# Pairwise group scores: seven members by scaled weights instead of five, weights laid out hidden-unit first

### What is the reference?

```python
first = jnp.sum(first_embed[group][..., 0], axis=1)
v = person_embed[group]                      # 512 x 48 x 256
iu, ju = np.triu_indices(G, k=1)             # 1128 pairs
e = v[:, iu, :] * v[:, ju, :]
h = jax.nn.sigmoid(jnp.einsum('bpd,dh->bph', e, W1) + b1)
a = jax.nn.sigmoid(jnp.einsum('bph,ho->bpo', h, W2) + b2)[..., 0]
a_hat = jax.nn.softmax(a, axis=1)
second = jnp.einsum('bpd,bp,d->b', e, a_hat, p)
return jax.nn.sigmoid(first + second) * 2.0 - 1.0
```

### Which lines change?

XH goes from 5 to 7. The pairs that are multiplied out go from 21 rows of 43 to 20 rows of 41 (903 to 820 for each of four groups and two halves of the embedding), the bank from 452 to 410 columns, and the pairs by scaled weights from 225 to 308. VectorE's share is 15 or 16 rows in turn, where it was 16. The scaled weights of a block (224 persons, where it was 160) lie hidden unit first: ScalarE writes 224 neighbouring elements, and a weight load of TensorE reads 32 elements that lie 224 elements apart. In the first block VectorE makes the weights of the first two quads in two operations, and ScalarE the rest in three parts. The last quad's hidden units have a place of their own, and several small buffers of the start and the end lie inside large ones.

```diff
-    XH = 5
+    XH = 7
...
-    BANK = (RINGED + 1) // 2
+    BANK = RINGED // 2
...
-    ROWS_DVE = 16
-    ROWS_DVE_LAST = (15, 15, 15, 14)
+    ROWS_DVE = (15, 16, 15, 16, 15, 16, 15, 16)
+    ROWS_DVE_LAST = (15, 14, 14, 13)
...
-        scaled_w = scaled[:, :, :].rearrange("p b (c r h) -> p b c r h", c=CH, h=CT)
+        scaled_w = scaled[:, :, :].rearrange("p b (c h r) -> p b c r h", c=CH, h=CT)
...
-                dve.wait_ge(s_heads_copied, 1)
-                for h in range(1 + HID):
-                    last = nc.vector.tensor_scalar(scaled_w[:, 0, 0, :, h], heads[:, 0, 0, :], weights[:, 0, h:h + 1], None,
-                                                   ALU.mult)
-                last.then_inc(s_scaled0, 1)
+                dve.wait_ge(s_heads_copied, CH)
+                for c in range(CH):
+                    own = scaled_w[:, 0, c, :, 0:1 + HID].rearrange("p (a g) h -> p a g h", g=BG)[:, :, 0:OWN * QB, :]
+                    by = heads[:, 0, c, :].rearrange("p (a g) -> p a g", g=BG)[:, :, 0:OWN * QB]
+                    of = weights[:, c, 0:1 + HID]
+                    nc.vector.tensor_tensor(own, bass.AP(by.tensor, by.offset, list(by.ap) + [[0, 1 + HID]]),
+                                            bass.AP(of.tensor, of.offset, [of.ap[0], [0, XH], [0, OWN * QB], of.ap[1]]),
+                                            ALU.mult).then_inc(s_scaled0, 1)
...
-                        last = nc.scalar.activation(scaled_w[:, block % 2, c, :, h], heads[:, block % 2, c, :], ACT.Copy,
-                                                    scale=weights[:, c, h:h + 1])
+                        to = scaled_w[:, block % 2, c, :, h].rearrange("p (a g) -> p a g", g=BG)[:, :, g0:BG]
+                        by = heads[:, block % 2, c, :].rearrange("p (a g) -> p a g", g=BG)[:, :, g0:BG]
+                        last = nc.scalar.activation(to, by, ACT.Copy, scale=weights[:, c, h:h + 1])
...
+                    here = last_hidden if quad == QUADS - 1 else hidden[:, slot, :]
```

More of the change, by code:

```diff
@@ L69, in group_scores_program @@
     SCALINGS = CH * (1 + HID)
+    OWN = 2
+    FIRST_SCALINGS = (SCALINGS // 2, SCALINGS * 3 // 4, SCALINGS)
     ROWS_FIRST = -(-BANK // RN)
-    ROWS_DVE = 16
-    ROWS_DVE_LAST = (15, 15, 15, 14)
+    ROWS_DVE = (15, 16, 15, 16, 15, 16, 15, 16)
+    ROWS_DVE_LAST = (15, 14, 14, 13)
     GATE_STRIDE = CT // QB
@@ L82, in group_scores_program @@
     assert D == CH * P and PAIRS == SEGS * SEG and GT * P == OB * G and 2 * QB * G == 3 * P and 1 + HID <= CT
-    assert RN % 2 == 1 and RINGED + MEMBER == PAIRS and BANK <= 512 and MEMBER + P <= 512 and CH * HEAD_ROWS <= 512
+    assert RN % 2 == 1 and RINGED == 2 * BANK and RINGED + MEMBER == PAIRS and BANK <= 512 and MEMBER + P <= 512 and CH * HEAD_ROWS <= 512
     assert STEPS * STEP_B == B and TILE_ROWS == STEPS * 2 * GT and STEP * QUARTER == SEG and BLOCKS % 2 == 0
-    assert GATE_ROWS <= GATE_STRIDE and P < HEAD_ROWS <= 2 * P and 2 * FG * PAIRS <= CH * HEAD_ROWS * CT
-    assert ROWS_FIRST < min(ROWS_DVE_LAST) and ROWS_DVE < ROWS and FETCH_EARLY < QUADS - STEP
+    assert GATE_ROWS <= GATE_STRIDE and P < HEAD_ROWS <= 2 * P and 2 * FG * PAIRS + PAIRS + SEG + 2 * P <= CH * HEAD_ROWS * CT
+    assert ROWS_FIRST < min(ROWS_DVE + ROWS_DVE_LAST) and max(ROWS_DVE) < ROWS and FETCH_EARLY < QUADS - STEP
     def rows_dve(quad):
-        return ROWS_DVE if quad < QUADS - STEP else ROWS_DVE_LAST[quad % STEP]
+        return ROWS_DVE[quad % BLOCK] if quad < QUADS - STEP else ROWS_DVE_LAST[quad % STEP]
     def scalings_until(quad):
         block, at = divmod(quad, BLOCK)
-        begin = 2 if block == 0 else 0
+        begin = OWN if block == 0 else 0
         return 0 if at < begin else SCALINGS * (at + 1 - begin) // (BLOCK - begin)
@@ L134, in group_scores_program @@
         raw_rows = sb("raw_rows", [IH, 2, P], I32)
-        rows_in = sb("rows_in", [IH, 2, P])
-        rows_neg = sb("rows_neg", [IH, 2, P])
-        rows_of_persons = sb("rows_of_persons", [IH, 2, P])
         person_idx = sb("person_idx", [P, TILE_ROWS], I32)
@@ L143, in group_scores_program @@
         oct_of = sb("oct_of", [P, OCTS_BLOCK])
-        firsts_octs = sb("firsts_octs", [P, FG, OCTS_BLOCK])
         gathered = sb("gathered", [P, 2, GT, D + 2])
@@ L149, in group_scores_program @@
         pairs = sb("pairs", [P, 2, CH, QB, 2 * BANK])
+        rows_in, rows_neg, rows_of_persons = [pairs[0:IH, 1, 0, t, 0:2 * P].rearrange("n (h r) -> n h r", h=2)
+                                              for t in range(3)]
         scaled = sb("scaled", [P, 2, CH * HEAD_ROWS * CT])
-        scaled_w = scaled[:, :, :].rearrange("p b (c r h) -> p b c r h", c=CH, h=CT)
+        scaled_w = scaled[:, :, :].rearrange("p b (c h r) -> p b c r h", c=CH, h=CT)
         hidden = sb("hidden", [P, 2, MEMBER + 2 * BANK])
@@ L155, in group_scores_program @@
         all_gates = scaled[:, 0, FG * PAIRS:2 * FG * PAIRS].rearrange("p (g w) -> p g w", g=FG)
-        last_gates = sb("last_gates", [TAIL, SEG])
+        spare = 2 * FG * PAIRS
+        last_hidden = scaled[:, 0, spare:spare + PAIRS]
+        last_gates = scaled[0:TAIL, 0, spare + PAIRS:spare + PAIRS + SEG]
+        spare += PAIRS + SEG
+        firsts_octs = scaled[:, 0, spare:spare + FG * OCTS_BLOCK].rearrange("p (g o) -> p g o", g=FG)
+        result = scaled[0:FG, 0, spare + P:spare + 2 * P]
         last_sums = sb("last_sums", [TAIL, SEG])
@@ L161, in group_scores_program @@
         last_rden = sb("last_rden", [P, 1])
-        result = sb("result", [FG, P])
         members = psum("members", [P, 2, 512])
@@ L290, in _ @@
                     sp.dma_start(last_sums[CT * s + STEP - 1:CT * (s + 1):GATE_STRIDE, :],
-                                 hidden[0:P:CT, (QUADS - 1) % 2, s * SEG:(s + 1) * SEG]).then_inc(s_last_sums, 16)
+                                 last_hidden[0:P:CT, s * SEG:(s + 1) * SEG]).then_inc(s_last_sums, 16)
                 sp.wait_ge(s_res, 1)
@@ L335, in _ @@
                                         base=0, pattern=[[-1, P]], channel_multiplier=1).then_inc(s_ident, 1)
-                nc.gpsimd.memset(pairs[:, :, :, :, RINGED:2 * BANK], 0.0)
                 nc.gpsimd.memset(scaled_w[:, :, :, :, 1 + HID:CT], 0.0).then_inc(s_filled, 1)
@@ L556, in make_last_gates @@
                     q = quad % STEP
+                    here = last_hidden if quad == QUADS - 1 else hidden[:, quad % 2, :]
                     return nc.tensor.matmul(gates_of[CT * s:CT * (s + 1), 0:SEG], gate_w[:, q, :],
-                                            hidden[:, quad % 2, s * SEG:(s + 1) * SEG], start=(q == 0), stop=(q == STEP - 1))
+                                            here[:, s * SEG:(s + 1) * SEG], start=(q == 0), stop=(q == STEP - 1))
                 def gates_behind(quad):
@@ L608, in _ @@
                     make_scores(quad, 1).then_inc(s_score, 1)
-                    if at == 0:
+                    if quad == 0:
+                        pe.wait_ge(s_scaled0, CH)
+                    elif quad == OWN or at == 0:
                         pe.wait_ge(s_scaled, block + 1)
-                    if quad == 0:
-                        pe.wait_ge(s_scaled0, 1)
                     last = make_member_scores(quad)
@@ L658, in scale_weights @@
                 def scale_weights(block, first, until):
+                    g0 = 0 if block else OWN * QB
                     for i in range(first, until):
                         c, h = divmod(i, 1 + HID)
-                        last = nc.scalar.activation(scaled_w[:, block % 2, c, :, h], heads[:, block % 2, c, :], ACT.Copy,
-                                                    scale=weights[:, c, h:h + 1])
+                        to = scaled_w[:, block % 2, c, :, h].rearrange("p (a g) -> p a g", g=BG)[:, :, g0:BG]
+                        by = heads[:, block % 2, c, :].rearrange("p (a g) -> p a g", g=BG)[:, :, g0:BG]
+                        last = nc.scalar.activation(to, by, ACT.Copy, scale=weights[:, c, h:h + 1])
                         if i == SCALINGS - 1:
@@ L676, in _ @@
                 act.wait_ge(s_heads_copied, 2)
-                scale_weights(0, SCALINGS // 2, SCALINGS)
+                scale_weights(0, 0, FIRST_SCALINGS[0])
                 act.wait_ge(s_const_ready, 1)
@@ L684, in _ @@
                         ring_quad(quad + 2)
-                    if quad >= 2:
-                        act.wait_ge(s_sumout[slot], sums_out(quad - 2))
-                    by_ring = hidden[:, slot, MEMBER:MEMBER + 2 * BANK].rearrange("p (s w) -> p s w", s=2)
+                    here = last_hidden if quad == QUADS - 1 else hidden[:, slot, :]
+                    by_ring = here[:, MEMBER:MEMBER + 2 * BANK].rearrange("p (s w) -> p s w", s=2)
                     if quad == QUADS - 1:
@@ L692, in _ @@
                         act.wait_ge(s_last_score, 2)
-                        nc.scalar.activation(hidden[:, slot, 0:MEMBER], by_member[:, 0:MEMBER], ACT.Tanh,
```

(9 more changed lines are left out.)

### Where does the old version spend its time?

How to read it: one execution, slowest core, us unless ns; L and a number is a source line. 1 busy time by engine, 2 the same in 40 slices (tenths; PEclk the granted TensorE clock), 3 DMA queues, 4 the chain that set the end, 5 groups by cost and what they waited for, 6 DMA issues and landing times.

```text
span 783.9 us, 39593 instructions
## 1 busy us (share of the span) xinstructions
PE 752.6 (96%) x17928; PEld 412.1 (53%) x17928; DVE 770.8 (98%) x345; ACT 621.9 (79%) x1644; POOL 695.2 (89%) x370
## 2 busy tenths in 40 slices
PE   4799999999999999999999999999999999999996
PEld 1355555555555555555555555555555555555554
DVE  6999999999999999999999999999999999999997
ACT  3579888887888888887887888888888888888544
POOL 6999998989899898998989899898988989888875
PEclk9999999999999999999999999999999999999998
DMA  4122332222232322322222232222223223222522
GB/s 48 34 49 43 53 51 44 49 44 44 50 53 38 52 47 40 54 45 48 47 42 48 47 51 46 49 43 47 49 43 54 41 45 51 41 51 45 176 65 58
DMA packets 25160, 39.75 MB, mean 51 GB/s; under 512 B 16348, under 2 KB 16592, under 8 KB 24992
## 3 DMA queue, kind: packets, MB, share of 16 engines
q0 software_dynamic: 10496, 28.02, 22.5%
q1 hardware_dynamic: 14136, 9.19, 4.2%
q10 hardware_dynamic: 360, 0.00, 0.0%
HBM read 32.64 MB, written 4.48 MB: 47 GB/s over the span
## 4 chain that ended last, share of the span: by engine, by line
DVE 68%; PE 13%; issue 13%; DMA 2%; POOL 2%; SPq 1%; ACT 1%; DVEq 0%; POOLq 0%; ACTq 0%
DVE pairs L450 68%; PE score L527 7%; PE members L515 2%; PE by_member L539 2%; POOL gathered L303 1%; PE gates_of L551 1%; SPq L286 1%; DMA gathered<-in_table_dram,soon_idx 1%; POOL pairs L328 0%; DMA last_sums<-hidden 0%; DMA heads_rows<-in_table_dram,heads_idx 0%; SPq L277 0%; PE by_member L521 0%; DMA raw_soon<-in_r_group_dram 0%; DMA gate_rows<-gates 0%
## 5 line engine op out<-in xcount | busy, mean ns | idle before, releaser
L450 DVE TENSOR_TENSOR pairs<-members,ringed 128x3784 f32<-128x3784 f32 (+2 forms) x256 | 749.2, 3003 | 2.1 <-ACT ringed L656 1.6
L328 POOL TENSOR_TENSOR pairs<-ringed 128x1720 f32<-128x1720 f32 (+1 forms) x128 | 464.8, 3631 | 28.1 <-PE score L527 24.1
L527 PE MATMUL score<-pairs,weights 128*32 128x452 f32 x4096 | 448.4, 553 | 3.1 <-DVE pairs L450 2.9
L662 ACT ACTIVATE scaled<-heads,weights 128x160 f32<-128x160 f32 x961 | 354.8, 564 | 0.0
L303 POOL DMA_INDIRECT gathered<-in_table_dram,person_idx x186 | 181.0, 973 | 38.3 <-issue 31.5
L702 ACT ACTIVATE hidden<-score,bias 128x904 f32<-128x904 f32 x127 | 129.3, 1018 | 98.3 <-PE score L527 95.4
L527 PEld LDWEIGHTS score<-pairs,weights 128*32 128x32 f32 x4096 | 115.5, 109 | 143.4 <-issue 128.2
L539 PEld LDWEIGHTS by_member<-ringed,scaled 128*32 128x32 f32 x10240 | 141.3, 110 | 82.1 <-issue 76.5
L539 PE MATMUL by_member<-ringed,scaled 128*32 128x47 f32 (+3 forms) x10240 | 150.1, 205 | 8.9 <-issue 5.6
L515 PE MATMUL members<-ident,gathered 128*128 128x128 f32 (+1 forms) x512 | 128.8, 303 | 2.7 <-DMA gathered<-in_table_dram,soon_idx 2.7
L551 PEld LDWEIGHTS gates_of<-hidden,gate_w 128*32 128x32 f32 x2976 | 77.0, 110 | 58.4 <-issue 45.3
(11 more groups left out here) (83 smaller groups left out, 63.6 us busy)
## 6 DMA issues: line engine op xcount, KB each, us to landing
gate_rows<-gates SPq DMA_DIRECT2D x372, 5.9 KB
gathered<-in_table_dram,person_idx POOLq DMA_INDIRECT x186, 3.8
sum_rows<-hidden SPq DMA_DIRECT2D x124, 17.6 KB
scaled<-gate_rows SPq DMA_DIRECT2D x1, 1692.0 KB, 7.6
scaled<-sum_rows SPq DMA_DIRECT2D x1, 1692.0 KB, 13.6
heads_rows<-in_table_dram,heads_idx POOLq DMA_INDIRECT x32, 3.6
scaled<-gate_rows SPq DMA_DIRECT2D x1, 493.5 KB, 4.5
scaled<-sum_rows SPq DMA_DIRECT2D x1, 493.5 KB, 5.7
```

Source lines behind the costliest of these rows:

```text
L328: nc.gpsimd.tensor_tensor(rows_of(quad, k0, ROWS + 1 - k0), repeated(ringed[:, quad % STEP, :, XH:G], ROWS + 1 - k0), ring_from(quad, k0, ...
L450: nc.vector.tensor_tensor(rows_of(quad, k0, nk), repeated(here[:, :, XH:G], nk), ring_from(quad, k0, nk), ALU.mult).then_inc(done, 1)
L527: last = nc.tensor.matmul(score[CT * t:CT * (t + 1), quad % 2, s, 0:BANK], weights[:, c, :], pairs[:, quad % 2, c, t, s * BANK:(s + 1) * B ...
L662: last = nc.scalar.activation(scaled_w[:, block % 2, c, :, h], heads[:, block % 2, c, :], ACT.Copy, scale=weights[:, c, h:h + 1])
```

### What were the times without the change?

| what | value |
|---|---|
| time, median of 3 runs | 785.13 us (784.93 to 788.98) |
| profiled execution, its own time | 785.61 us |
| its span in the trace | 783.9 us |
| TensorE (PE) busy | 752.6 us, 96% |
| its weight loads (PEld) busy | 412.1 us, 53% |
| VectorE (DVE) busy | 770.8 us, 98% |
| ScalarE (ACT) busy | 621.9 us, 79% |
| GpSimd (POOL) busy | 695.2 us, 89% |
| granted TensorE clock, mean | 0.997 |
| chain that ended last | DVE 68%, PE 13%, issue 13% |

### What was expected?

VectorE was taken to bound the kernel at 5.83 us a quad, then TensorE at 5.70 us; 128 x 0.13 = 16 us saved, plus perhaps 1 us at the start, gave 768 us, range 752 to 835 us.

### What happened to the run time?

New time over old: 1.192, so slower.

The changed kernel took 936.5 us (median of 4 runs, 935.13 to 938.46) against 785.95 us before (median of 4 runs): a ratio of 1.192, 95% interval 1.190 to 1.195, so 19% slower.

What follows compares the result with a forecast made beforehand.

Steps and rivals of the forecast that it cites:

- VectorE bounds the kernel before, and its share shrinks by 8%: VectorE's two products in the steady state: 5.83 us a quad, falling by 0.44 us to 5.39 us.
- GpSimd gives back about 0.5 us of 3.6 us a quad: GpSimd's share of a quad: falls from 1720 to 1476 elements, about 0.5 us of 3.6 us.
- TensorE takes over: TensorE becomes the bound: at most 0.4 us of slack before, its need rising 0.05 us to between 5.48 and 5.88 us.
- 112 member matmuls take 1.15 us, by the rate of the 80 before: TensorE's member scores: 80 matmuls held it 0.82 us, so 112 take 1.15 us, 0.33 us more a quad.
- The rival: TensorE's member scores: stepping doubles four loads to 0.082 us, 6.85 us a quad, about 915 us; slower in all 0.35.
- TensorE's quad at 5.70 us, and so 768 us, were the loads not slowed: TensorE's whole quad: 5.70 us, 0.13 us under today's, saving 16 us over 128 quads; forecast 768 us.
- ScalarE: 224 packed elements cost no more than 160 strided ones, and it stays off the path: ScalarE's scalings: 0.37 us each for 160 elements 128 bytes apart; 224 packed ones should cost no more.
- A shorter start may give 1 us: Start of the kernel: being shorter, it may save 1 us beyond the 16 us from the quads.

### Why was the prediction wrong?

**Main cause: the weight loads that step through memory.** The new layout puts the 32 elements of a load 896 bytes apart, and four loads with their matmuls took 94 ns (89 ns where no transpose of heads follows) instead of 41 ns. With 28 such sets a quad the member scores went from 0.82 to 2.63 us, TensorE's quad from about 5.5 to 7 us, and the kernel to 936.5 us. With the layout put back and all else left as changed it took 809.6 us; with the layout alone, five members as before, it took 880.4 us.

- *VectorE bounds the kernel before, and its share shrinks by 8%.* Right: by the mean durations of its two products it went from 4.09 + 1.93 = 6.02 us a quad (they overlap a little) to 3.58 + 2.03 = 5.60 us, 0.42 us for the 0.44 us forecast. But it was no longer what counted: it waits 162.4 us in 750 us.
- *GpSimd gives back about 0.5 us of 3.6 us a quad.* It gave back less, 0.3 us (its mean fell from 3.63 to 3.31 us), and stays off the path.
- *TensorE takes over.* Right: it holds 95% of the last chain, and still 90% with loads of neighbouring elements, all else as changed.
- *112 member matmuls take 1.15 us, by the rate of the 80 before.* This is the step that failed. It took the pace of the loads over from a layout in which their elements were neighbours. Where the loads took neighbours again, all else as changed, the 112 took 1.22 us where a transpose of heads follows them and 1.15 us, the median, where none does, so the count was priced right; the stepping was put at nothing in the likeliest case, and it made 2.63 us of it.
- *The rival: stepping doubles a set of four loads and matmuls to 82 ns, and the kernel takes about 915 us.* This is what happened, with a set at 94 ns. It stood outside the range, which ended at 835 us. The hint was in the trace of the kernel before: the member scores ran at 41 ns a set where a bank of 452 columns took 1.55 us for four sets, so a set of 45 columns had only 0.04 us to hide four loads in, and nothing showed that a slower load would fit. The Trainium skill, "SBUF — State Buffer", section "Door 1: The DMA port swizzle", says that two or more accesses in each 16-byte line run at full bandwidth and that each crossing to a new line pays. The runs agree for weight loads: a step of 8 bytes between the elements was free (1.22 us for the 112), one of 16 bytes was not (1.83 us); and the 896 bytes of the change cost still more (2.63 us).
- *TensorE's quad at 5.70 us, and so 768 us, were the loads not slowed.* Too low. With loads of neighbours the parts of TensorE's quad (two banks of scores, gates, transposes, member scores) did add up to 5.67 us at their medians, but a quad lasted 5.94 us and the kernel 812 us. The rest is 0.27 us a quad in which TensorE pauses with nothing to wait for. The kernel before loses about 20 us in 600 us in a like way, nearly all in its member scores, but VectorE waited only 0.2 us of these and set the time; with TensorE as the bound each pause counts. They all but vanish where the member scores are slowed: about 4 us in 600 us at a step of 16 bytes, 1 us in 750 us at 896 bytes. That would fit instructions arriving late at an engine that runs them quickly. No run tried it, but the trace with loads of neighbours speaks for it: it holds the packets of the instruction queue (q8; 173 of 16 KB, one for about 255 of the 44,048 matmuls and loads), and of TensorE's 25 idle stretches of over 0.1 us between 100 and 700 us, 20 end 1.2 to 1.6 us after such a packet has ended (all 25 hold 9 us of the excess of about 28 us), where a moment at random does so in about one case of eleven. In the kernel before only 3 of 23 do, so what makes the pauses there stays open.
- *ScalarE: 224 packed elements cost no more than 160 strided ones, and it stays off the path.* Nearly: 0.37 us each against 0.34 us from start to start, and it holds 1% of the last chain. Packing was worth little at 160 elements (0.33 us for 0.34 us) and 0.09 us at 224; it freed ScalarE, which would have been 91% busy with seven members, but it moved the stride to the engine that was to become the bound.
- *A shorter start may give 1 us.* The start is indeed shorter: the second quad's scores began 1.1 us earlier, at 29.77 us.

### What carries over to other kernels?

When a layout cannot suit both its writer and its reader, give the neighbouring elements to the engine that will be the bound after the change, and ask how long each reader's operation has to hide the access: a load of 32 columns under 45 columns of matmul has no slack. A step of 8 bytes (two elements side by side) cost the loads nothing here, so a layout that gives each side a little can be looked for between the two extremes. And a forecast in which another engine takes over has to price that engine's quad by its mean, pauses included, since its old slack no longer covers them.

### What did the runs show of the hardware that was not expected?

The cost of a stepping weight load (32 fp32 columns of 128 rows, sets of four with their matmuls of 41 to 47 columns) is nothing at 8 bytes, grows at 16 bytes and is larger again at 640 bytes, but no larger at 896. The times are those of the member scores where a transpose of heads follows, from start to start: 1.22, 1.22, 1.83 and 2.63 us over 28 sets, and 1.89 us over 20 sets for 640 bytes:

| step between elements | a set of four |
|---|---|
| 4 bytes | 44 ns |
| 8 bytes | 44 ns |
| 16 bytes | 65 ns |
| 640 bytes (five members) | 95 ns |
| 896 bytes | 94 ns |

Why the far steps cost more than 16 bytes, no run shows. ScalarE's writes were less touchy than expected: 160 elements 128 bytes apart took 0.34 us each in a row, packed 0.33 us; at 224 elements it was 0.46 and 0.37 us.
